# The feed-forward part of a four-layer attention kernel: plain float32 products instead of three products of rounded parts

## The diff under test

Only the MLP changes. Its weights are loaded as float32 and used as loaded; the `split` tokens are gone. xnT and hT are single float32 tiles: one ScalarE operation takes each PSUM tile (Identity with scale and bias, or GELU with bias) into them, and neither a second pass nor VectorE's copy and subtraction follow. Each group of three float32r products becomes one float32 product of the same shape. The costs by which `up` and `down` are merged with other layers' tokens are set from 0.8 and 2.3 to 0.55 and 1.75.

```diff
--- before.py
+++ after.py
@@ -1101,9 +1101,9 @@
 def feed_forward(a, sem, x, ident, identb, minus_half, t, order, ring, own_banks, emptied, before):
 
     nf = FF // P
-    w1, w2, raw1, raw2, g2, be2, b2, gf, bf, b1 = (t[n] for n in ("w1", "w2", "raw1", "raw2", "g2", "be2", "b2", "gf", "bf", "b1"))
-    xh, xnT, full, hT, st, mv, sd = (t[n] for n in ("xh", "xnT", "full", "hT", "st", "mv", "sd"))
-    loaded, rounded = sem("loaded"), sem("rounded")
+    w1, w2, g2, be2, b2, gf, bf, b1 = (t[n] for n in ("w1", "w2", "g2", "be2", "b2", "gf", "bf", "b1"))
+    xh, xnT, hT, st, mv, sd = (t[n] for n in ("xh", "xnT", "hT", "st", "mv", "sd"))
+    loaded = sem("loaded")
     of = lambda *what: [tok for tok in order if tok[0] in what]
     stats, moments, normed = (Tally(sem(n), of("norm" if n == "normed" else "stats")) for n in ("stats", "moments", "normed"))
     spreads, roots = Tally(sem("spread"), of("spread")), Tally(sem("root"), of("root"))
@@ -1111,16 +1111,11 @@
     biased = Tally(sem("biased"), first_norms)
     scaled, shifted = (Tally(sem(n), [one for one in first_norms if one[0:2] not in QUICK]) for n in ("scaled", "shifted"))
     closed = Tally(sem("closed"), [one for one in first_norms if one[0:2] in QUICK])
-    cuts = of("turn", "up")
-    wholes, highs, lows = (Tally(sem(name), tokens) for name, tokens in (
-        ("wholes", [t for t in cuts if t[0] == "turn" or t[2] % 2 == 0]), ("highs", [t for t in cuts if t[0] == "up" and t[2] % 2]),
-        ("lows", cuts)))
     nload = 3
-    weights = ((w1, raw1), (w2, raw2))
-
-    def split_of(token):
+
+    def target_of(token):
         what, n, k = token
-        return (xnT if what == "turn" else hT)[:, :, k, SPAN[n][0]:SPAN[n][1]]
+        return (xnT if what == "turn" else hT)[:, k, SPAN[n][0]:SPAN[n][1]]
 
     def sync(sp):
         def step(token):
@@ -1131,8 +1126,8 @@
                 sp.wait_ge(*before["vals"])
                 for wait in before["written"]:
                     sp.wait_ge(*wait)
-                load_weight(sp, raw1, a["L0_xattn_w1"], loaded)
-                load_weight(sp, raw2, a["L0_xattn_w2"], loaded)
+                load_weight(sp, w1, a["L0_xattn_w1"], loaded)
+                load_weight(sp, w2, a["L0_xattn_w2"], loaded)
                 load_row(sp, t["rows"], a["L0_rows"], loaded)
 
         return step, None
@@ -1140,12 +1135,7 @@
     def gpsimd(pool):
         def step(token):
             what, *args = token
-            if what == "split" and args[0] % 2:
-                k, = args
-                parts, raw = weights[k // 2]
-                pool.wait_ge(rounded, k)
-                pool.tensor_tensor(parts[:, 1], raw[:], parts[:, 0].bitcast(F32), ALU.subtract).then_inc(rounded, 1)
-            elif what == "root":
+            if what == "root":
                 n, time = args
                 pool.wait_ge(*spreads.after(("spread", n, time)))
                 power_root(pool, sd[time][:, :, CHUNKS[n][0]:CHUNKS[n][-1] + 1], minus_half).then_inc(roots.sem, 1)
@@ -1189,11 +1179,13 @@
                 own_banks.wait_free(pe, token)
                 bk = own_banks.bank(token)
                 if (n, f) == (0, 0):
-                    pe.wait_ge(rounded, 4)
+                    pe.wait_ge(loaded, 16 * nload)
                 if f == 0:
-                    pe.wait_ge(*lows.after(("turn", n, ND - 1)))
-                products(pe, bk[:, 0:WIDTH[n]], [(w1[:, :, k, f * P:(f + 1) * P], split_of(("turn", n, k)))
-                                                 for k in range(ND)]).then_inc(own_banks.ready, 1)
+                    pe.wait_ge(*ring.emptied(("turn", n, ND - 1)))
+                for k in range(ND):
+                    ins = pe.matmul(bk[:, 0:WIDTH[n]], w1[:, k, f * P:(f + 1) * P], target_of(("turn", n, k)),
+                                    start=k == 0, stop=k == ND - 1)
+                ins.then_inc(own_banks.ready, 1)
             elif what == "down":
                 n, i = args
                 own_banks.wait_free(pe, token)
@@ -1201,10 +1193,9 @@
                 hold_pace(pe, bk, identb, PACED.get((MLP, *token), 0))
                 for f in range(nf):
                     if i == CHUNKS[n][0]:
-                        pe.wait_ge(*lows.after(("up", n, f)))
-                    for a_, b_ in PARTS:
-                        ins = pe.matmul(bk[0:ROWS[i], 0:D], hT[:, a_, f, AT[i]:AT[i] + ROWS[i]], w2[:, b_, f, :],
-                                        start=f == 0 and (a_, b_) == PARTS[0], stop=f == nf - 1 and (a_, b_) == PARTS[-1])
+                        pe.wait_ge(*own_banks.emptied(("up", n, f)))
+                    ins = pe.matmul(bk[0:ROWS[i], 0:D], hT[:, f, AT[i]:AT[i] + ROWS[i]], w2[:, f, :],
+                                    start=f == 0, stop=f == nf - 1)
                 ins.then_inc(own_banks.ready, 1)
 
         return step, None
@@ -1212,34 +1203,19 @@
     def scalar(act):
         def step(token):
             what, *args = token
-            if what == "split" and args[0] % 2 == 0:
-                k, = args
-                parts, raw = weights[k // 2]
-                act.wait_ge(loaded, 16 * nload)
-                if k:
-                    act.wait_ge(rounded, k)
-                act.activation(parts[:, 0], raw[:], ACT.Copy).then_inc(rounded, 1)
-            elif what in ("turn", "up"):
+            if what in ("turn", "up"):
                 n, k = args
                 place = ring if what == "turn" else own_banks
-                at = cuts.index(token)
-                if at == 0:
+                if (what, n, k) == ("turn", 0, 0):
                     act.wait_ge(loaded, 16 * nload)
                 act.wait_ge(*place.filled(token))
                 bk = place.bank(token)
-                if at >= NCUTS:
-                    act.wait_ge(*lows.after(cuts[at - NCUTS]))
-                if what == "up" and k % 2:
-                    act.activation(full[:, at % NCUTS, 0:WIDTH[n]], bk[:, 0:WIDTH[n]], ACT.Gelu, bias=b1[:, k:k + 1])\
+                if what == "turn":
+                    act.activation(target_of(token), bk[:, 0:WIDTH[n]], ACT.Identity, scale=gf[:, k:k + 1],
+                                   bias=bf[:, k:k + 1]).then_inc(emptied["turns"], 1)
+                else:
+                    act.activation(target_of(token), bk[:, 0:WIDTH[n]], ACT.Gelu, bias=b1[:, k:k + 1])\
                        .then_inc(emptied["s"], 1)
-                    return
-                last = emptied["turns" if what == "turn" else "s"]
-                for dst, done in ((full[:, at % NCUTS, 0:WIDTH[n]], wholes.sem), (split_of(token)[:, 0], last)):
-                    if what == "turn":
-                        ins = act.activation(dst, bk[:, 0:WIDTH[n]], ACT.Identity, scale=gf[:, k:k + 1], bias=bf[:, k:k + 1])
-                    else:
-                        ins = act.activation(dst, bk[:, 0:WIDTH[n]], ACT.Gelu, bias=b1[:, k:k + 1])
-                    ins.then_inc(done, 1)
 
         return step, None
 
@@ -1283,19 +1259,6 @@
                                                  ALU.add).then_inc(closed.sem, 1)
                         return
                     normalise(dve, xh[:, i, :], xin[:, i, :], mv[time], sd[time], i, True).then_inc(normed.sem, 1)
-            elif what in ("turn", "up"):
-                n, k = args
-                place = ring if what == "turn" else own_banks
-                at = cuts.index(token)
-                dve.wait_ge(*place.emptied(token))
-                dst = split_of(token)
-                if what == "turn" or k % 2 == 0:
-                    dve.wait_ge(*wholes.after(token))
-                else:
-                    dve.tensor_copy(dst[:, 0], full[:, at % NCUTS, 0:WIDTH[n]]).then_inc(highs.sem, 1)
-                    dve.wait_ge(*highs.after(token))
-                dve.tensor_tensor(dst[:, 1], full[:, at % NCUTS, 0:WIDTH[n]], dst[:, 0].bitcast(F32),
-                                  ALU.subtract).then_inc(lows.sem, 1)
             elif what == "down":
                 n, i = args
                 rows = ROWS[i]
@@ -1324,7 +1287,6 @@
 
 
 LAG0, LAG1 = 2, 4
-NCUTS = 3
 QUICK = ((1, 0),)
 EARLY_VALS = 6
 
@@ -1356,7 +1318,6 @@
     down = lambda n: [("down", n, i) for i in CHUNKS[n]]
     early = tag(1, norms(0, 0) + norms(0, 1) + [("bias", 0)]) + [(2, "begin")] + tag(1, turn(0))
 
-    main = spread(main, tag(1, [("split", k) for k in range(4)]), second // 2, second)
     at = main.index((0, "turn", NQ - 1, 0)) + 1
     main = spread(main, early, at, len(main) - 20)
     order += main[:14] + [(1, "load"), (2, "load")] + main[14:]
@@ -1390,7 +1351,7 @@
 
 
 
-COSTS = {"up": 0.8, "down": 2.3, "qk": 0.7, "flip": 0.4, "vals": 0.5, "ring": 0.3, "shift": 0.1, "row": 0.1, "turn": 0.3, "mix": 0.4,
+COSTS = {"up": 0.55, "down": 1.75, "qk": 0.7, "flip": 0.4, "vals": 0.5, "ring": 0.3, "shift": 0.1, "row": 0.1, "turn": 0.3, "mix": 0.4,
          "out": 0.9}
 HELD = ("scores", "values", *COSTS)
 
@@ -2430,13 +2391,8 @@
 
```

(9 more changed lines are left out.)

## The computation

```python
def _L0_xattn_ref(x, context, ...):
    ...                                    # causal attention, 16 heads
    x = x + attn_out
    hdn = _ln(_ln(x, g2, be2), gf, bf) @ w1 + b1      # 256 -> 1024
    hdn = jax.nn.gelu(hdn, approximate=False)
    x = x + (hdn @ w2 + b2)                           # 1024 -> 256
    return x
...
x = _L0_xattn_ref(x, ctx_1024, ...)   # causal attention + MLP
x = _L1_xattn_ref(x, ctx_1024, ...)   # window attention + linear attention
x = _L2_xattn_ref(...)                # attention with weights and a mask
x = _L3_xattn_ref(...)                # attention with folded projections
```

## Where the time went without the edit

| what | before |
|---|---|
| time, two runs | 380.12 and 387.79 us, median 383.96 us |
| profiled execution: its own time, and its span | 380.18 us, 378.5 us (cores 376.3 to 378.5) |
| granted TensorE clock, by core | 0.991 to 1.000 |
| TensorE matmul (PE) busy | 345.8 us, 91% of the span |
| TensorE weight load (PEld) busy | 233.4 us, 62% |
| VectorE (DVE) busy | 250.9 us, 66% |
| ScalarE (ACT) busy | 195.8 us, 52% |
| GpSimd (POOL) busy | 121.3 us, 32% |
| chain of waits that ended last | PE 72%, DVE 13%, ACT 7%, issue 4%, DMA 2% |

### One profiled run, no edit

One profiled execution on the slowest core, in us unless ns is written; L12 is line 12 of the kernel. 1 busy time (PEld: TensorE's weight loads), 2 busy tenths in 40 slices (PEclk: granted clock), 3 DMA queues, 4 the chain that ended last, 5 costly groups with the idle time before them and its releaser, 6 DMA issues.

```text
span 378.5 us, 7550 instructions; the slowest of 8 cores (376.3 to 378.5 us)
## 1 busy us (share of the span) xinstructions
PE 345.8 (91%) x2811; PEld 233.4 (62%) x2811; DVE 250.9 (66%) x601; ACT 195.8 (52%) x340; POOL 121.3 (32%) x192
## 2 busy tenths in 40 slices
PE   5997889989989999889999989999979999989995
PEld 1555434434434444438897765777746878878994
DVE  5467879888988999216665665674127784497841
ACT  1366025636776547787253649656535444344460
POOL 4135001020625161321411384719604200223560
PEclk9999899999999999999999999999999999999999
DMA  7269999870000000000003999852770000000000
GB/s 216 84 122 122 126 129 107 246 214 3 1 2 2 0 2 2 4 0 4 2 0 51 103 105 107 226 198 67 235 229 0 2 1 3 0 2 0 2 29 29
DMA packets 16458, 26.26 MB, mean 69 GB/s; under 512 B 2650, under 2 KB 11802, under 8 KB 15650
## 3 DMA queue, kind: packets, MB, share of 16 engines
q1 hardware_dynamic: 16246, 25.76, 36.4%
q10 hardware_dynamic: 176, 0.02, 0.0%
HBM read 16.49 MB, written 0.53 MB: 45 GB/s over the span
## 4 chain that ended last, share of the span: by engine, by line
PE 72%; DVE 13%; ACT 7%; issue 4%; DMA 2%; POOL 1%; ACTq 0%; POOLq 0%; DVEq 0%
PE banks L800 10%; PE banks L776 8%; PE banks L740 8%; PE banks L245 7%; DVE nmx_causal L1040 5%; PE banks L713 5%; PE banks L282 4%; PE banks L1206 4%; PE banks L738 3%; PE banks L730 3%; PE banks L1870 2%; PE banks L2173 2%; PE banks L825 2%; DMA qs_window<-parts_window 2%; PE banks L811 2%
## 5 line engine op out<-in xcount | busy, mean ns | idle before, releaser
L1040 DVE TENSOR_REDUCE nmx_causal<-banks 64x1 f32<-64x512 f32 (+5 forms) x176 | 88.6, 549 | 10.4 <-PE banks L740 8.6
L924 ACT ACTIVATE probs_causal<-banks 128x640 f32<-128x640 f32 (+3 forms) x84 | 64.9, 799 | 37.8 <-PE banks L776 24.0
L740 PE MATMUL banks<-ks_causal,qs_causal 96*64 96x512 bf16 (+5 forms) x176 | 56.7, 337 | 2.5 <-DVE nmx_causal L1040 1.5
L776 PE MATMUL banks<-qs_causal,ks_causal 97*128 97x256 bf16 (+4 forms) x256 | 41.1, 270 | 2.9 <-ACT probs_causal L924 2.9
L800 PE MATMUL banks<-probs_causal,v_causal 128*17 128x256 f32 (+4 forms) x512 | 39.0, 377 | 1.4 <-ACT oT_causal L935 1.2
L647 POOL TENSOR_SCALAR_AFFINE_SELECT probs_causal<-probs_causal 128x512 f32<-128x512 f32 (+3 forms) x24 | 13.2, 551 | 81.0 <-ACT probs_causal L924 80.9
L776 PEld LDWEIGHTS banks<-qs_causal,ks_causal 97*128 97x128 bf16 (+1 forms) x256 | 22.4, 100 | 12.9 <-ACT probs_causal L924 6.1
L740 PEld LDWEIGHTS banks<-ks_causal,qs_causal 96*128 96x128 bf16 (+1 forms) x176 | 17.4, 100 | 20.1 <-DVE nmx_causal L1040 9.6
L647 POOL TENSOR_SCALAR_AFFINE_SELECT probs_window<-probs_window 128x512 f32<-128x512 f32 (+1 forms) x40 | 21.6, 547 | 17.2 <-ACT probs_window L924 15.5
L1040 DVE TENSOR_REDUCE nmx_window<-banks 128x2 f32<-128x384 f32 x32 | 17.3, 557 | 10.0 <-PE banks L740 9.7
L282 PE MATMUL banks<-identb 128*128 128x512 bf16 x59 | 17.2, 438 | 4.9 <-POOL near L600 4.4
(11 more groups left out here) (259 smaller groups left out, 719.7 us busy)
## 6 DMA issues: line engine op xcount, KB each, us to landing
ks_causal<-parts_causal SPq DMA_DIRECT2D x24, 137.6 KB
fs_weighted<-in_fside SPq DMA_DIRECT2D x4, 616.0 KB, 5.3
raw_ff<-in_L_xattn_w SPq DMA_DIRECT2D x2, 1024.0 KB, 7.5
qs_causal<-parts_causal SPq DMA_DIRECT2D x24, 72.0 KB
qs_window<-parts_window SPq DMA_DIRECT2D x24, 64.0 KB, 4.8
ks_window<-parts_window SPq DMA_DIRECT2D x12, 99.2 KB
xk_causal<-in_x_keys SPq DMA_DIRECT2D x2, 512.0 KB, 4.8
wk_folded<-in_L_xattn_wk SPq DMA_DIRECT2D x1, 1024.0 KB, 6.3
```

What stands on the lines that cost most here:

```text
L740: ins = pe.matmul(bk[0:rows, c:c + m], qs[q][0:KR, h, query:query + rows], ks[q][0:KR, h, key:key + m], start=cover is None, stop=True, sk ...
L776: ins = pe.matmul(banks[0:nk, at + side, o:o + n], ks[q][0:kr, 2 * pair + side, key:key + nk], qs[q][0:kr, 2 * pair + side, q0:q0 + n], st ...
L924: ins = act.activation(dst, src, ACT.Exp, scale=DH ** -0.5)
L1040: dve.tensor_reduce(dst, src, AX.X, ALU.max, negate=True).then_inc(ring.done["v"], 1)
```

## On the chip

The kernel now needs 1.1% more time.

| | before | after |
|---|---|---|
| time, median | 381.03 us (10 runs) | 384.63 us (11 runs) |
| ratio after / before | | 1.0111, 95% interval 1.0081 to 1.0141 |
| span of the profiled execution | 378.5 us | 382.9 us |
| its cores that were granted a full clock all through | 376.3 to 378.0 us | 380.0 and 380.2 us |

Executions with some cores at a lower clock for long (up to 421.63 us) are left out of the ratio, not of the medians. The kernel became 1.1% slower, about 4.2 us by the ratio.

What follows compares the result with a forecast made beforehand. The prediction took TensorE to set the pace in the MLP: 5.8 us more for products, less 0.5 us at the second turn and 0.7 us in the causal stage, +4.6 us on 380.2, about 385 us, 8 times in 10 between 380.5 and 390.

Steps and rivals of the forecast that it cites:

- The price of the plain product: One plain float32 product of 256 columns in the MLP, estimated at 0.45 us in a long row, 0.56 us for 320.
- The sum on TensorE: Up and down products of the MLP: 1.9 + 1.4 + 2.5, about 5.8 us more for TensorE.
- the up products (times w1) of the 320 columns: Up of chunk 0 in the MLP: 16 x 0.56 = 9.0 us for 7.1, 1.9 us more.
- those of the 256 columns: Up of chunk 1 in the MLP: 16 x 0.45 = 7.2 us for 5.8, 1.4 us more.
- the five down tiles (times w2): Down products of the MLP: 40 x 0.45 = 18 us for 40 x 0.39 = 15.5, 2.5 us more.
- that of the old three in the down tiles: Three float32r products of 256 columns, priced at 3 x 12.4 / 96 = 0.39 us.
- What came back in the MLP: Second turn, chunk 1: the shorter turn hides most of its wait for ScalarE, about 0.5 us back.
- What came back in the causal stage: Weight splits leave the causal stage, ScalarE and GpSimd lose about 4 and 9 us of work; 0.7 us back.
- its slower case of 389 us: 0.49 us holds in long rows, nothing comes back, tokens merge less well: about 389 us; slower by over 2%: chance 0.20.
- net of +4.6 us: Whole kernel: 5.8 - 0.5 - 0.7 = +4.6 us on 380.2, about 385 us.

## Looking back

### Why the prediction was right, and which of its terms were off

**The main cause.** The kernel became 1.1% slower (ratio 1.0111, interval 1.0081 to 1.0141) because the MLP is bound by TensorE (busy 7.95 of 8 us in 172 to 180 us before), and one plain float32 product costs TensorE more than the three float32r products that it replaces: 0.432 us for 256 columns (6.91 us for 16) against 3 x 0.120 = 0.360 us (5.76 us for 48), and 0.544 us for 320 columns against 0.445 us (8.71 and 7.12 us for the same 16). With the products alone changed, and all splitting work left in place, the MLP took 40.0 us in place of 34.0 (+5.9 us before rounding) and the kernel 1.5% more time (1.0079 to 1.0220). The work taken from the other engines gives about half of that back: with the splits alone gone and three products kept, the kernel took 0.9918 of the time before (0.9889 to 0.9947). The two halves add up stage by stage: +5.9 us of products, -0.9 us in the MLP and -2.0 us in the causal attention ahead of it make +3.0 us, where the kernel after is 3.1 us later at the first score of the next layer.

**The price of the plain product.** The prediction took 0.45 us for 256 columns, an estimate under a group's busy time per product of 0.49 us. It was 0.432 us in a long row. At 2.4 GHz, the level of the full granted clock of this stretch, 256 columns would take 256 / 2.4 = 107 ns if each took one cycle (an estimate). The plain product took 0.432 us, four of these and 5 ns; the float32r product took 0.120 us, one and 13 ns. The Trainium skill, "FP8 and Floating Point Precision", section "TensorE Precision Notes", says that true FP32 makes four passes through the array. The trace agrees, with 0.432 us for four times 107 ns. Four times the columns in place of three would be a third more; the measured loss is a fifth, (0.432 - 0.360) / 0.360, as the three float32r products had 13 ns each on top of their columns. What these 13 ns are is not shown: in 172 to 180 us the weight loads were busy for 7.97 of 8 us before and for 5.20 us after, so they may have a part in it, and no run separates the two.

**The sum on TensorE.** Predicted +5.8 us for the dearer products, measured +5.8 us by the distance of starts (+5.9 us by the length of the MLP with the products alone changed), but by terms that missed both ways: the up products (times w1) of the 320 columns cost 1.6 us more (1.9 predicted), those of the 256 columns 1.15 us (1.4), the five down tiles (times w2) 3.1 us (2.5). The price of the plain product was set too high, and that of the old three in the down tiles too high as well, 0.39 us where the long row shows 0.360, since 12.4 us for 96 records counts the modelled tail of each tile; by the distance of starts the third down tile took 2.95 us and takes 3.50 us. That the sum came out right is thus luck: two errors cancelled. Where the products of a tile follow each other, the distance of starts is the price.

**What came back in the MLP.** Predicted 0.5 us, measured 0.9 us. At the second turn (the transposes of the later 256 columns) PE waited twice for ScalarE, which evicted each bank twice. The kernel before, core 6:

```profile
184.96 0.60 PE L1181 MATMUL banks<-ident,xh_ff 128*128 128x128 f32 x4
...
186.45 0.67 PE L699 MATMUL banks<-ctxT,wc_window 128*128 128x77 f32 x4 [0.48 <-ACT xnT_ff L1239]
187.36 0.67 PE L699 MATMUL banks<-ctxT,wc_window 128*128 128x77 f32 x4 [0.24 <-ACT xnT_ff L1239]
187.83 3.11 PE L1206 MATMUL banks<-w_ff,hT_ff 128*128 128x256 f32 x24
```

From the turn to the next down tile this is 2.87 us; after, with neither wait, it is 1.99 us. The prediction counted on hiding only most of the wait.

**What came back in the causal stage.** This is the term that was mis-sized: 0.7 us predicted for the causal attention ahead of the MLP, 2.0 us measured (133.1 to 133.3 us before, 131.1 to 131.3 us after). The prediction reasoned from busy shares, PE 23.79 of 25 us in the one window from 90 to 115 us, and not from the waits. Three waits of PE for ScalarE held the time, and only the first lay in that window. A wait of 0.83 us at 112.5 us stood behind a 1.91 us ScalarE copy of a weight and is gone; one at 155 us went from 1.20 to 0.87 us; one at 163 us, behind the second passes of the first turn, went from 1.19 to 0.44 us. Together they gave 1.9 us. With only the weights' split put back into the kernel after, the first two returned (0.84 and 1.21 us) and the stage took 132.4 to 132.6 us; the third stayed at 0.44 us. The prediction did not name the activations of the first 320 columns, which are turned and evicted among the last attention steps, so it gave nothing for the third.

**The order of tokens.** The prediction counted an order merged less well by the altered costs into its slower case of 389 us. The costs changed nothing at all: with the old ones put back every engine on every core ran the same instructions in the same order. It is no part of the loss.

**The forecast time.** 385 us with a range of 380.5 to 390, against a measured median of 384.63 us. The prediction's net of +4.6 us is close to the ratio's +4.2 us (3.1 to 5.4 us by its interval), but luck is in it: with the returns at their measured sizes its sum would have been 5.8 - 0.9 - 2.0 = +2.9 us, close to the +3.1 us of the stages. The gap between stages and ratio is of the size of the scatter. Over all executions on record, the cores at full clock ended after 377.1 us on average before (39 cores, 376.0 to 378.3 us), after 380.7 us in the kernel after (26 cores, 379.3 to 382.0 us) and after 380.4 us with the old costs, which is the same order of instructions (12 cores); that is +3.2 to +3.6 us. The time is that of the slowest of eight cores, and a stretch at half clock moves it. The slowest core of the after, core 2, in its profiled execution: a wait of PE, then the stretches around it (us, then busy us and instructions of PE, PEld, DVE, ACT, POOL; then granted clock, DMA share, GB/s):

```profile
253.52 0.61 PE L776 MATMUL banks<-qs_window,ks_window 97*128 97x192 bf16 x8 [1.16 <-DMA qs_window<-nmT_window]
...
252.00:255.00 3.00, 1.84 (x24) 1.24 (x22) 1.17 (x4) 1.40 (x3) 0.00 (x0) 1.00 0.84 289
256.00:258.00 2.00, 2.00 (x14) 1.71 (x14) 1.23 (x6) 0.00 (x0) 1.01 (x2) 0.50 0.00 0
250.00:260.00 10.00, 8.45 (x80) 6.38 (x79) 5.25 (x15) 3.32 (x6) 2.32 (x4) 0.83 0.52 178
```

Its PE waited 1.16 us for a DMA and was busy for 1.84 of 3 us, then ran at half the full clock for a few us. No other core had such a stretch there in this execution; in the profiled execution with the old costs, the same order of instructions, core 2 waited 1.39 us at the same place and its clock was 0.50 in 256 to 258 us too, and core 2 of the kernel before had neither. Core 2 took 162.7 us from the first window score to the end and ended at 382.9 us, while cores at full clock took 160.0 and 160.3 us and ended at 380.0 and 380.2 us. In the profiled execution before, the slowest core, at 378.5 us, had lost 1 us to such a stretch between 40 and 50 us. How much of the 4.2 us beyond the stages' 3.1 us is scatter, and whether the later start of the next layer brings such waits on, is not shown.

### What to carry to other kernels

Price the replacement on the engine that bounds the stage first: a change that frees 28 us on three other engines lost here to 5.9 us on TensorE. To read what freed engines give back, add up the waits of the bounding engine by releaser, one by one, also in the stage before, where early steps of this one are interleaved; a busy share of 95% in one window of 25 us led to 0.7 us, and the waits that fell away, two of them outside the window, made 1.9 us. Before blaming or crediting an order of steps, compare the orders in the traces: here a changed cost table moved no instruction. In this kernel, with TensorE full, three float32r products were the cheaper form, splitting included; that the plain product pays where TensorE has slack is likely but was not tested.

### What the runs showed of the hardware that was not expected

A plain float32 product costs little beside four cycles for each column: 0.432 us for 256 columns and 0.544 us for 320, a slope of 1.75 ns a column, against 4 / 2.4 = 1.67 ns for four cycles of the full clock (2.4 GHz). The float32r product pays more beside its columns, 13 ns for 256 (0.120 us) and 15 ns for 320 (7.12 / 48 = 0.148 us against 0.133 us).

A GpSimd copy that rounds a 128 x 2048 weight to float32r took 1.89 us, where the subtraction of the same size took 4.53 us. In the run with the splits away two such copies stood at the place of the old split, and the causal stage was as short as without them (131.2 to 131.3 us, and 131.1 to 131.3 us without).
